# A recurrent layer with a sorted mixture of experts, then a head-attention layer with a gated mixture: the residual and the statistics between the two move into the expert tiles, the tiles' weights are copied by ScalarE, and the second gate is worked out in two halves

### What is the reference?

```python
x = L0_attn_x                                   # 32 x 256 x 128 = 8192 tokens of 128 values
xn = _layernorm(x)
s = _L0_attn_ref(xn, ...)                       # four projections, a scan along time, heads, Wo
g = _silu(_L0_ffn_ref(xn, ...))                 # each token: experts h and h+1, h from its first two values
x = x + s * g
xn = _layernorm(x)
s = _L1_attn_ref(xn, ...)                       # 16x16 scores between the heads of one token
g = _silu(_L1_ffn_ref(xn, ...))                 # softmax gate over 8 experts, top 2, all experts computed
x = x + s * g
```

```python
probs = jax.nn.softmax(x @ gate_w.T + gate_b, axis=-1)
_, topi = jax.lax.top_k(probs, K)
onehot = jax.nn.one_hot(topi, E, dtype=probs.dtype)
cw = jnp.einsum('bske,bsk->bse', onehot, probs[..., :K])
```

### What does the change do?

- `x` is copied in DRAM into the right half of a new tensor `sx` (256 values for each token), and each block of `s` is stored to its left half. `s` now carries the factor 0.5, by ScalarE's scale and a halved bias row.
- For each expert tile GpSimd gathers the rows of `sx` three tiles ahead. VectorE multiplies the tile's output by s, adds x, and takes mean and variance of each row (two instructions); GpSimd scatters rows of 130 values (x, mean, variance) two tiles behind. These are four more small VectorE instructions and one more indirect DMA for each tile.
- The copy of the class's weights (128x1032) goes from VectorE to ScalarE. There are 8 row buffers in place of 6.
- Between the layers the pass over all tokens on VectorE (residual, statistics) is gone. The loaded rows bring mean and variance with them. VectorE normalises the first eight blocks, ScalarE the other eight, each block into a buffer of its own.
- Only blocks 0 to 7 are transposed and gated ahead of the second layer. Blocks 8 to 15 are transposed and gated between the expert steps of its first block (the last one in its second block).
- The gate weights are worked out in two halves of 32 tiles, inside the first and the second block.

```diff
-NU = 6
+NU = 8
...
+    RX = P + 2
     xs = nc.dram_tensor("xs", [NTL * P, RW], fp).ap()
-    gs = nc.dram_tensor("gs", [ntok, P], fp).ap()
+    sx = nc.dram_tensor("sx", [ntok, 2 * P], fp).ap()
+    gs = nc.dram_tensor("gs", [ntok, RX], fp).ap()
...
+        xn_at = [wts[:, n * NT:(n + 1) * NT] for n in (0, 1, 2, 3, 6, 7, 8, 9, 14, 15, 16, 17, 4, 5)] + [o1, oT1]
+        xn1 = [lay(a, "p (j d) -> p j d", j=TB) for a in xn_at]
...
+        logits = [banks[3][:, 0:NR * E], lg1]
...
-        GROUPS = ((0, 1), (1, 3), (3, 5), (5, 8))
+        HALF = NB // 2
+        GROUPS = ((0, 1), (1, 2), (2, 4), (4, 6), (6, 8))
+        WHOLE = 3
...
+            sp.dma_start(sx[:, P:2 * P], x).then_inc(sx_in, 16)
+            def store_s(n):
+                sp.wait_ge(a_bo.sem, a_bo.at(n, 1))
+                sp.dma_start(sx_v[:, n * TB:(n + 1) * TB, 0:P], s_all[:, n * TB:(n + 1) * TB, :]).then_inc(sx_in, 16)
+            for n in range(NB - 2):
+                store_s(n)
...
+            for n in range(NB - 2, NB):
+                store_s(n)
...
-                sp.dma_start(g_all[:, c * CH:(c + 1) * CH, :], g_v[:, c * CH:(c + 1) * CH, :]).then_inc(g_in[c], 16)
+                sp.dma_start(xrow[:, c * CH:(c + 1) * CH, :], g_v[:, c * CH:(c + 1) * CH, :]).then_inc(g_in[c], 16)
...
+            def gather_sx(k, u, loads):
+                pool.wait_ge(e_ld[u], loads * 16)
                 pool.sem_inc(pool_turn, 1)
-                nc.gpsimd.indirect_dma_start(gs, bass.IndirectOffsetOnAxis(xsb[u][:, P:RW].bitcast(i32), 0), gout[u], None,
+                nc.gpsimd.indirect_dma_start(sxg[u], None, sx, bass.IndirectOffsetOnAxis(xsb[u][:, P:RW].bitcast(i32), 0),
+                                             bounds_check=ntok - 1, oob_is_err=False).then_inc(e_gx[u], 16)
+            def scatter_rows(k, u):
+                pool.wait_ge(e_st.sem, e_st.at(k, 1))
+                pool.sem_inc(pool_turn, 1)
+                nc.gpsimd.indirect_dma_start(gs, bass.IndirectOffsetOnAxis(xsb[u][:, P:RW].bitcast(i32), 0), row[u], None,
                                              bounds_check=ntok - 1, oob_is_err=False).then_inc(e_sc[u], 16)
...
+            AHEAD = 3
+            def tile0(k, u, loads, early=False, left=AHEAD):
+                if left >= AHEAD:
+                    gather_sx(k + AHEAD, (u + AHEAD) % NU, loads + (u + AHEAD) // NU)
+                if not early:
+                    scatter_rows(k - 2, (u - 2) % NU)
...
+            pool.wait_ge(sx_in, 16 * (NB + 1))
...
+            scatter_rows(TL - 2, REST - 2)
+            scatter_rows(TL - 1, REST - 1)
...
+            def class_weights(k, b, start=False):
+                c = act.value_load(tcls[0:1, bass.ds(k, 1)], min_val=0, max_val=E - 1)
+                if not start:
+                    act.wait_ge(e_r0.sem, e_r0.at(k - 2, 1))
+                    act.wait_ge(e_r1.sem, e_r1.at(k - 2, 1))
+                av_(wc[b], w1x[:, bass.ds(c, 2), :], ACT.Copy).then_inc(e_wc.sem, 1)
...
+                if not last:
+                    class_weights(k + 2, b)
...
+            def deviations1(c0, c1):
+                for c in range(c0, c1):
+                    act.wait_ge(g_in[c], 16)
+                t_ = slice(c0 * CH, c1 * CH)
+                av_(rstd_all[:, t_], xrow[:, t_, P + 1], ACT.Sqrt, bias=eps1[:, 0:1]).then_inc(sd2_ready, 1)
...
+            def normalise1(n):
+                act.wait_ge(nmr_ready, 1 + (n >= HALF + HALF // 2))
+                for j in range(TB):
+                    t = n * TB + j
+                    r = av_(xn1[n][:, j, :], x_all[:, t, :], ACT.Identity, scale=rstd_all[:, t:t + 1], bias=nmr_all[:, t:t + 1])
+                r.then_inc(b_xn.sem, 1)
+            def copy_logits(n):
+                act.wait_ge(b_lgp.sem, b_lgp.at(n - HALF, 1))
+                av_(lg1[:, (n - HALF) * TB * E:(n - HALF + 1) * TB * E], banks[0][:, 0:TB * E], ACT.Copy).then_inc(b_lg, 1)
...
+                if first:
+                    exp_gate(0)
+                    copy_xT(HALF)
+                    normalise1(HALF + 5)
+                if second:
+                    copy_logits(NB - 1)
                 hidden_step(i, 1)
+                if first:
+                    copy_logits(HALF)
                 copy_wT(i)
                 weigh_expert(i, p, 0)
+                if first:
+                    copy_xT(HALF + 1)
+                    normalise1(HALF + 6)
...
-                expert_step(i, p, 2)
+                expert_step(i, p, 2, weave=first)
+                if first:
+                    normalise1(HALF + 7)
                 if not first:
                     tanh1(i - 1, 1 - p)
+                if second:
+                    exp_gate(1)
                 exps(i, p, 1, first)
-                expert_step(i, p, 3)
...
+            deviations1(*GROUPS[0])
+            deviations1(*GROUPS[1])
+            copy_xT(0)
+            copy_xT(1)
+            deviations1(*GROUPS[2])
+            copy_xT(2)
             copy_kv(0, 0, True)
+            deviations1(*GROUPS[3])
+            copy_xT(3)
+            normalise1(HALF)
+            deviations1(*GROUPS[4])
+            for n in range(4, HALF):
+                copy_xT(n)
+                normalise1(n + HALF - 3)
             relu_hidden(0, 1, 0, edge=True)
             layer1(0, 0, first=True)
-            with act.Fori(0, (NB - 2) // 2) as r:
+            layer1(1, 1, second=True)
+            with act.Fori(1, (NB - 2) // 2) as r:
+                layer1(r * 2, 0)
                 layer1(r * 2 + 1, 1)
-                layer1(r * 2 + 2, 0)
+            layer1(NB - 2, 0)
             layer1(NB - 1, 1, last=True)
...
-            def tile0(k, u, first=False, copy=True):
+            def times_s(k, u, loads):
+                dve.wait_ge(e_gx[u], loads * 16)
+                dve.wait_ge(e_g.sem, e_g.at(k, 1))
+                v.tensor_tensor(gout[u], gout[u], sxg[u][:, 0:P], ALU.mult).then_inc(e_gs.sem, 1)
+            def add_x0(k, u):
+                dve.wait_ge(e_gs.sem, e_gs.at(k, 1))
+                v.tensor_tensor(row[u][:, 0:P], gout[u], sxg[u][:, P:2 * P], ALU.add).then_inc(e_x.sem, 1)
+            def stats1(k, u):
+                dve.wait_ge(e_x.sem, e_x.at(k, 1))
+                v.bn_stats(st1[u % 2], row[u][:, 0:P]).then_inc(e_bn.sem, 1)
+            def mean_var1(k, u):
+                dve.wait_ge(e_bn.sem, e_bn.at(k, 1))
+                dve.sem_inc(st_turn, 1)
+                v.bn_aggr(row[u][:, P:RX], st1[u % 2]).then_inc(e_st.sem, 1)
...
-                if not first:
+                if early >= 1:
                     outputs0(k - 1, 1 - b)
-                if copy:
-                    dve.wait_ge(e_r0.sem, e_r0.at(k, 1))
-                    dve.wait_ge(e_r1.sem, e_r1.at(k, 1))
-                    class_weights(k + 2, b)
-                if not first:
+                if early >= 2:
+                    add_x0(k - 2, (u - 2) % NU)
+                if early >= 1:
                     silu0(k - 1, (u - 1) % NU)
+                if early >= 2:
+                    stats1(k - 2, (u - 2) % NU)
+                if early >= 1:
+                    times_s(k - 1, (u - 1) % NU, loads - (u == 0))
+                if early >= 2:
+                    mean_var1(k - 2, (u - 2) % NU)
...
-            dve.wait_ge(a_bo.sem, a_bo.at(NB, 0))
-            def residual0(c):
-                c_ = slice(c * CH, (c + 1) * CH)
-                dve.wait_ge(g_in[c], 16)
-                link(v.scalar_tensor_tensor(s_all[:, c_, :], s_all[:, c_, :], 0.5, g_all[:, c_, :], ALU.mult, ALU.mult))
-                link(v.tensor_tensor(x_all[:, c_, :], x_all[:, c_, :], s_all[:, c_, :], ALU.add))
-                stats(c)
...
-                dve.wait_ge(sd2_ready, n)
+            stats1(TL - 2, REST - 2)
+            times_s(TL - 1, REST - 1, NI)
+            mean_var1(TL - 2, REST - 2)
+            add_x0(TL - 1, REST - 1)
+            stats1(TL - 1, REST - 1)
+            mean_var1(TL - 1, REST - 1)
+            def normalise1(i):
+                for j in range(TB):
+                    t = i * TB + j
+                    r = v.tensor_scalar(xn1[i][:, j, :], x_all[:, t, :], xrow[:, t, P:P + 1], rstd_all[:, t:t + 1], ALU.subtract, ALU.mult)
+                r.then_inc(b_xn.sem, 1)
+            v.tensor_scalar(hbp[:, :], bp_bc, 0.5, None, ALU.mult)
+            def inverse_deviations(n):
+                c0, c1 = GROUPS[n]
+                t_ = slice(c0 * CH, c1 * CH)
+                for c in range(c0, c1):
+                    dve.wait_ge(g_in[c], 16)
+                dve.wait_ge(sd2_ready, n + 1)
                 link(v.reciprocal(rstd_all[:, t_], rstd_all[:, t_]))
-                v.scalar_tensor_tensor(nmr_all[:, t_], mv_all[:, t_, 0], -1.0, rstd_all[:, t_], ALU.mult, ALU.mult).then_inc(norm_ready, 1)
-            v.tensor_scalar(hbp[:, :], bp_bc, 0.5, None, ALU.mult)
-            for n, (c0, c1) in enumerate(GROUPS):
-                for c in range(c0, c1):
-                    residual0(c)
```

(216 more changed lines are left out.)

43 lines of the change are left out of this document (10 added, 33 removed).

### Where does the old version spend its time?

One profiled execution on the slowest core, in us unless ns is written; L12 is line 12 of the kernel. 1 busy time (PEld: TensorE's weight loads), 2 busy tenths in 40 slices (PEclk: granted clock), 3 DMA queues, 4 the chain that ended last, 5 costly groups with the idle time before them and its releaser, 6 DMA issues.

```text
span 1055.8 us, 20309 instructions
## 1 busy us (share of the span) xinstructions
PE 950.1 (90%) x5675; PEld 726.6 (69%) x5676; DVE 867.5 (82%) x1412; ACT 648.6 (61%) x1655; POOL 616.0 (58%) x396
## 2 busy tenths in 40 slices
PE   0769999799999999991798999999999999999994
PEld 0335555499999999991775667666766666666663
DVE  6857989656666666666839999999999999999996
ACT  1346777444334444342765888887787788877874
POOL 0075566112222222220005899999999999999997
PEclk9879999999999999995557999999999999999997
DMA  9960000011111111116000000000000000000001
GB/s 262 219 206 25 28 30 30 4 31 38 36 36 36 33 33 33 33 30 170 11 1 2 11 12 22 20 20 20 20 16 5 20 20 20 20 20 20 10 1 30
DMA packets 61072, 43.21 MB, mean 41 GB/s; under 512 B 7128, under 2 KB 54498, under 8 KB 61040
## 3 DMA queue, kind: packets, MB, share of 16 engines
q1 hardware_dynamic: 56720, 34.38, 13.1%
q0 software_dynamic: 4320, 8.43, 2.5%
HBM read 20.97 MB, written 17.83 MB: 37 GB/s over the span
## 4 chain that ended last, share of the span: by engine, by line
PE 40%; DVE 35%; issue 16%; SPq 3%; DMA 3%; POOL 2%; ACT 1%; DVEq 1%; POOLq 0%; ACTq 0%
PE bank L1279 12%; PE bank L1290 12%; DVE work L1042 10%; DVE work L1046 9%; PE bank L1209 5%; PE bank L1319 4%; DVE bank L1050 2%; DMA xs<-work 2%; SPq L375 2%; PE bank L1233 2%; PE bank L1234 1%; DVE work L1077 1%; DVE st_all L788 1%; DVE work L907 1%; PE bank L1350 1%
## 5 line engine op out<-in xcount | busy, mean ns | idle before, releaser
L1319 PE MATMUL bank<-work,l_sb 128*128 128x512 f32 x512 | 247.3, 606 | 0.3
L501 POOL TENSOR_TENSOR work<-work 128x2048 f32<-128x2048 f32 x49 | 184.3, 3762 | 98.1 <-ACT work L691 98.1
L479 POOL DMA_INDIRECT gs<-work x71 | 69.1, 974 | 198.3 <-DVE work L967 180.0
L1209 PEld LDWEIGHTS bank<-l_sb,wts 128*128 128x128 f32 x1024 | 134.2, 194 | 58.3 <-issue 42.0
L509 POOL TENSOR_TENSOR work<-work 128x512 f32<-128x512 f32 x128 | 163.2, 1275 | 9.8 <-ACT work L667 7.2
L667 ACT ACTIVATE work<-bank,work 128x128 f32<-128x128 f32 x512 | 146.1, 371 | 28.9 <-PE bank L1209 28.2
L1042 DVE TENSOR_TENSOR work<-bank,work 128x2048 f32<-128x2048 f32 x64 | 146.2, 2284 | 0.6
L1046 DVE TENSOR_REDUCE work<-work 128x256 f32<-128x2048 f32 x64 | 145.2, 2269 | 0.1
L1319 PEld LDWEIGHTS bank<-work,l_sb 128*128 128x128 f32 x512 | 90.5, 193 | 77.3 <-issue 57.7
L1209 PE MATMUL bank<-l_sb,wts 128*128 128x128 f32 x1024 | 136.9, 277 | 3.0 <-ACT work L667 3.0
L1279 PE MATMUL bank<-work 128*128 128x128 f32 x1136 | 139.6, 277 | 0.0
(11 more groups left out here) (176 smaller groups left out, 1506.6 us busy)
## 6 DMA issues: line engine op xcount, KB each, us to landing
xs<-work SPq DMA_DIRECT2D x8, 580.5 KB, 12.8
work<-xs SPq DMA_DIRECT2D x71, 64.5 KB, 1.8
x_all<-in_x SPq DMA_DIRECT2D x8, 512.0 KB, 7.2
wts<-gs SPq DMA_DIRECT2D x8, 512.0 KB, 7.5
work<-s_all SPq DMA_DIRECT2D x16, 256.0 KB, 2.4
out<-wts SPq DMA_DIRECT2D x16, 256.0 KB, 2.3
wts<-in_w1b SPq DMA_DIRECT2D x1, 2322.0 KB, 17.6
l_sb<-in_l SPq DMA_DIRECT2D x3, 512.0 KB
```

Source lines behind the costliest of these rows:

```text
L501: nc.gpsimd.tensor_tensor(a[:, :, 0:HD, :].rearrange("p h d g -> p h g d"), a_b, v_b, ALU.mult).then_inc(b_av.sem, 1)
L1209: last = mm(dst[:, j * P:(j + 1) * P], src[:, j * P:(j + 1) * P], rhs, start=True, stop=True)
L1319: mm(banks[4 + k % 2][:, :], l_sb[n - 1][:, e, :], xT[p] if n == 1 else h1s[e % 2], start=True, stop=True).then_inc(b_h.sem, 1)
```

### What were the times without the change?

| | before |
|---|---|
| median of 3 runs | 1058.37 us (1057.67 to 1060.3) |
| the profiled execution: its time / its span | 1057.58 us / 1055.8 us |
| granted TensorE clock, mean of the span | 0.94 |
| busy share: PE, DVE, ACT, POOL | 90%, 82%, 61%, 58% |
| recurrent part of layer 1 | 0 to about 210 us |
| expert tiles (71) | about 210 to 477 us |
| residual, normalisation, transposes, gate | about 477 to 557 us |
| blocks of the second layer (16) | about 557 us to the end |

### Did it help?

New time over old: 1.0329, so slower.

| | before | after |
|---|---|---|
| median | 1058.51 us (1057.67 to 1060.3) | 1092.49 us (1091.21 to 1098.28) |
| ratio | | 1.0329, interval 1.029 to 1.0368: slower |
| span of the profiled execution | 1055.8 us | 1090.7 us |
| load of the rows issued (end of the expert stage) | 479.47 us | 517.84 us |
| first gate weights done, ready to be loaded | 556.6 us | 567.6 us |

The 34.9 us of the spans divide at the load of the rows. Up to it the kernel loses 38.4 us. From there to the first gate weights it gains 27.4 us (77.1 to 49.8). By product (1,2) only 2.1 us of that are left, and another 1.3 us come after it. (A product is named by block and tile, both counted from 0.)

What follows compares the result with a forecast made beforehand. Between the layers one chain of waits was taken to bound the kernel, in the expert tiles TensorE's 3.68 us period. 1058.4 less 26 us for the bridge plus 4 us for the tiles gave 1036 us, range 1018 to 1057.

Steps and rivals of the forecast that it cites:

- the tail of the last tile: End of the expert stage: s, x and the statistics add about 2 us, so rows land near 486.
- It fits, barely; I charge 4 us in all: Expert tiles: ScalarE, 2.14 us idle a tile, takes a copy of at most 1.4 us and a register load; 4 us charged.
- the other side: Expert tiles: ScalarE's load, copy and waits stretch each by 0.5 us, 36 us over 71 tiles, about 1068 us; slower 0.11.
- the bridge: Between the layers: residual pass gone, half the gate first; gate weights near 524, not 556.6, 32 us earlier; 26 us net.
- The small work on VectorE and the doubled indirect transfers: Expert tiles: VectorE loses a 0.70 us copy, gains about 0.9 us of small work; 4 us in all covers the first gather.
- Half clock on TensorE: Between the layers: TensorE transposes and gates at half clock, about 2.5 us a block when fed.
- So little is caught up, but VectorE enters it about 35 us ahead ... 26 us net: Second layer: both engines full, VectorE enters about 35 us ahead, TensorE has some slack against it; 26 us net for the bridge.
- The terms themselves: Given back for the second half of the gate: 12 to 20 us of TensorE in the first block, 7 us of VectorE.

### Why was the prediction wrong?

I expected about 22 us less (1036 us, range 1018 to 1057) and the kernel took 34 us more (1092.5 us for 1058.5). The main cause is the order of work on ScalarE in the expert tiles: it lengthened each tile from 3.68 to about 4.18 us, 34.1 us in all. In the profiled executions (34.9 us more) the kernel lost 38.4 us up to the load of the rows that ends the expert stage, where the sum had 6 (4, and about 2 for the tail of the last tile). Behind that load it gained 3.5 us, where the sum had about 28 (26, net of the tail).

**The step that failed: "It fits, barely; I charge 4 us in all".** The prediction asked whether ScalarE has time for the copy of a class's weights: 2.14 us idle a tile against at most 1.4 us for the copy. It has; the copy took only 1.06 us. But the place decides, not the sum. The change puts the copy behind two steps that wait for others: the copy of the next tile's transposed rows, which TensorE makes only after the present tile's first products, and the tanh. TensorE's next products need these weights. So a ring closes, a chain of steps that comes back to its own start, 4.15 us long in the tile read (first products 2.02 us, transpose and its copy, tanh, a register load, 1.06 us for the weights, and the steps of signalling), longer than TensorE's own 3.68 us. TensorE's second products, which used to hide such latencies, are not on it. Between the copies of the rows of tiles 2 and 70 the kernel before needs 250.4 us and the changed one 284.6 us: 34.1 us more, 0.50 us a tile. Moving only this copy to the same place in the kernel before made it 36 us slower (1.0345, interval 1.0327 to 1.0362). Keeping the copy on ScalarE but ahead of the rows' copy brought the changed kernel to 1061.07 us, against 1062.79 us for the kernel before on that chip, with the period back at 3.68 us. Putting it back on VectorE gave 1061.74 us in a single execution, with a period of 3.69 us. The prediction named a longer tile as the way to the other side, with 0.5 us a tile and 36 us, which is the size that was measured; its 1068 us also counted on the 26 us of the bridge. It gave that way too small a chance (0.11), because it compared loads and never followed one tile around the two engines.

**The small work on VectorE and the doubled indirect transfers.** Expected free, and they are: with the copy off the ring the period is 3.68 us with all of them in place. The tail of the last tile cost 2.6 us more, about 2 us had been charged. Of the 38.4 us lost up to the load, 34.1 are the ring, 1.7 had arisen by the third tile (why, no run shows) and 2.6 are the tail.

**The bridge, from the load of the rows to the first gate weights: the mechanism right, the gain 7 us too large.** The prediction had the rows land 2 us later and the weights come 32 us earlier, so about 35 us counted from the rows; measured were 27.4. Half clock on TensorE was read rightly: 0.50 from 520 to 540 us, the lower of its two levels (1.2 of 2.4 GHz), and a block's transposes and gate took about 2.5 us there, as forecast. But its matmuls for the first queries and keys (L1466) stand behind the third gate, and the load that they need landed 7.07 us after its issue amid the loads of the rows (median of all such loads 2.4 us). So TensorE stood still for 2.80 us at 536.02 and for another 1.17 us ahead of the next gate.

**"So little is caught up, but VectorE enters it about 35 us ahead ... 26 us net": wrong.** Of the gain of 27.4 us, 3.5 us reach the end. The first work of each tile in the second layer is VectorE's product of queries and keys. Counted from the load of the rows, VectorE was 29.4 us ahead at that of the first block's third tile, and 2.1 us ahead at that of the second block's third tile: 56.9 us from one to the other, where the kernel before needs 29.6. Leaving the second half of the gate out of blocks 0 and 1 gave that back: this stretch took 29.6 us again, and the kernel stood at 1.0052 of before, not 1.0329. The terms themselves were on record (12 to 20 us of TensorE, 7 of VectorE, together 19 to 27 of a gain of 32), and the sum took only about 6 us off: it counted VectorE's lead as kept. VectorE's products wait for what ScalarE copies out of TensorE's results, so its lead lasts only as long as these two are ahead as well. The trace divides the 27 us: 5.0 up to the second block's first tile, 10.7 to its second tile, 11.6 to its third. The second part has VectorE's wait of 6.42 us for the last logits, and in it TensorE's clock fell once more (0.74 of full from 602 to 606 us, where the kernel before has 1.00 from 575 us on): two groups of its products took 3.00 and 1.73 us where 1.96 and 1.05 are usual. The third part is the rest of the second gate on VectorE, 10.7 us where the first half's took 5.2, for a reason told below.

In block 0 the same kind of ring is at work. The chain of waits of the changed kernel in one of its experts:

```profile
581.33 1.82 PE bank L1440 x4
583.14 0.91 PE bank L1330 x8
...
584.07 1.14 ACT work L730 x4
585.21 0.50 ACT s_all L768
...
585.75 1.06 PE bank L1472 x8
586.81 1.82 PE bank L1440 x4
```

Expert products, ScalarE's weighing, then its copy of a transpose that TensorE had finished about 0.4 us before, the gate product, the next expert: 5.48 us, while TensorE's own work (1.82, 0.91 and 1.06 us and the transpose of 0.63) is 4.4. This is read from the trace; no run changed the order, so how much of the 5.0 us lost in block 0 is the order, and how much TensorE's added work, stays open.

So the change as built would be worth almost nothing even without the ring in the expert stage: with that alone mended, the kernel was 0.2% faster than before. No run mended both.

### What carries over to other kernels?

When an operation moves to an engine with idle time, don't compare sums: write down what the operation now stands behind on that engine, what those steps wait for, and who needs its result, and add up the ring if one closes. If it is longer than the period of the bottleneck, the ring is the new period, and a change of order can mend it at no cost, as it did here. Work woven into a saturated stage is to be taken off the gain in full (here the second half of the gate took 27 us), unless a row shows the idle time that it goes into.

### What did the runs show of the hardware?

VectorE instructions with two inputs in SBUF, the cores' on-chip memory, took longer beside GpSimd. In the gate weights of the second half (timeline of the changed kernel):

```profile
623.13 3.94 POOL L555 TENSOR_TENSOR work<-work 128x2048 f32<-128x2048 f32 x1
...
623.48 0.42 DVE L1230 TENSOR_REDUCE wts<-wts 128x32 f32<-128x256 f32 x1
...
623.94 3.40 DVE L1231 TENSOR_TENSOR wts<-wts 128x256 f32<-128x256 f32 x1
...
627.32 1.27 POOL L563 TENSOR_TENSOR work<-work 128x512 f32<-128x512 f32 x1 [0.25 <-ACT work L730]
627.38 1.49 DVE L1232 TENSOR_TENSOR wts<-wts,rows_sb 128x256 f32<-128x256 f32 x1
```

L1231 took 3.40 us and L1232 1.49 us; in the first half, with GpSimd idle, they took 0.43 us each. Each ends about 0.3 us behind the GpSimd instruction that ran when it began, and the reduction, with one input, took its 0.42 us beside the same instruction. With three others of the gate (0.84, 0.92 and 1.26 us, where 0.42, 0.42 and 0.22 are usual) this stretches the second gate by about 6 us. The changed kernel with the other order on ScalarE shows the same two instructions at 3.40 and 1.48 us. The Trainium skill ("SBUF — State Buffer", section "Who interferes with whom") states that a VectorE instruction with two SBUF inputs contends with a GpSimd instruction that reads SBUF. It also states that the port pair which the two share is held as an exclusive lock, and that a reduction never contends. The trace agrees: each slow instruction ends just behind GpSimd's, and the reduction keeps its time. No run here changed one of the two engines' work alone, so the cause is the page's, not shown by experiment.

ScalarE's copy of 128x1032 took 1.06 us where VectorE's took 0.70 us, and with the register load ahead of it ScalarE stood idle for 0.30 us in most tiles (22.2 us over the 71). The Trainium skill ("VectorE: DVE Perf Modes", section "The TRN2 errata — SBUF-src ops pay a fixed extra latency per instruction") gives ScalarE, from SBUF to SBUF, 224 cycles and one for each element at 1.2 GHz, by which this copy would take an estimated 1.05 us; the trace agrees with 1.06.
